# Attention over an adjacency matrix: where the reciprocals of the softmax sums are turned

## The chip, the cores and the metric

The kernel runs on one core of a Trainium2 chip. The metric is device time in microseconds (us). The engines that matter are TensorE (PE; its weight loads stand apart as PEld), VectorE (DVE), ScalarE (ACT), GpSimd (POOL) and the DMA queue of SyncE (SP). Each runs its own list of instructions in order, and they meet at semaphores.

## The reference

```python
def reference(x, adj, Wq, Wk, Wv, Wo):           # x [8, 1024, 512], adj [8, 1024, 1024], f32
    h = maximum(layernorm(x), 0)
    q, k, v = split_heads(h @ Wq.T), split_heads(h @ Wk.T), split_heads(h @ Wv.T)   # 16 heads of 32
    a = einsum('bhnd,bhmd->bhnm', q, k) * 512**-0.5 + (adj + adj)[:, None]
    a = where(any(a != 0, axis=-1), a, -inf)
    p = softmax(a, axis=-1)                       # nan -> 0
    o = einsum('bhnm,bhmd->bhnd', p, v)
    return x + merge_heads(o) @ Wo.T
```

## The kernel before

The 8 batches run one after the other. The 16 heads of a batch are 4 groups of HPG = 4 heads of HD = 32 columns, and the 1024 rows are 8 tiles of 128. A unit `u` is one head on one tile: 128 of a batch, 1024 in all. Eight units, two tiles by four heads of one group, make a product `n`: the multiplication by V, so there are 128 products. The main loop runs over slots `u`, on every engine with its own list for the slot.

In an ordinary slot TensorE computes the scores of a unit three ahead (L718), turns the 128x1024 probabilities of unit `u` by eight transposes into two PSUM banks (`turn_probs`, L728), four to a bank, and does a part of a "piece". VectorE takes the scores out of PSUM, adds adj and finds the maximum (`bias_and_max`, L970), and copies the second bank of turned probabilities to `probT` (`copy_turned`, L980); ScalarE does the exponential with its row sum (L884) and copies the first bank (L893). The second four transposes of unit `u+1` wait until the second bank has been copied (`s_copy[1]`). Pieces are all the rest that TensorE has to do: projections of K and Q (L781), of V (L792), the output projection (L820), turns of a LayerNorm tile (L808) and the sums "z" and "zt". `schedule()` writes out by hand in which slots of a batch each piece runs.

A slot whose `u` is a multiple of 8 is that of a product. VectorE does two `bias_and_max` there, and none in the next slot. On TensorE `times_v` (L743, 64 matmuls) multiplies the eight units' turned probabilities by V into `heads_out`, a half of PSUM bank 6, in which partition h * 32 + d is column d of head h. `copy_turned` of this slot waits for `times_v` (`s_pv`), as it overwrites a chunk that `times_v` reads.

The row sums of the softmax lie the other way: one column for each of the eight units, one partition for each row. So the reciprocals have to be turned. VectorE's `reciprocals(n)` (L993 to L1002) makes them in five small operations: the reciprocal, two operands for the test whether a row is all zero, the test, and the product, which it writes as `rec_rep`, each of the eight columns repeated 32 times. TensorE turns `rec_rep` by two transposes (`turn_rec`, L753) into `rec_out`, the other half of bank 6, behind `times_v`; ScalarE copies that to `o_norm` (`copy_rec`, L923), and VectorE multiplies it with `heads_out` (`normalise`, L1047). GpSimd then splits `o_norm` into two parts (L664, L666).

VectorE's list for a product's slot is: pieces to evacuate, two `bias_and_max`, the sums of adj over rows in the first four products of a batch (`adj_sums`, L987), `reciprocals`, in 56 of the products the statistics of a row tile for the next batch's LayerNorm (`tile_stats`, `tile_mean`, L1014 and L1018), `copy_turned`, `normalise`.

GpSimd adds up each of the eight adj tiles of a batch ahead of `adj_sums`: 1024 columns to 512 (L603), to 256 (L606) and to 128 (L610, the `leaf`), and VectorE reduces the leaves of two tiles at once, 128x256 to 128x2.

Of the kernel before, what the change touches and what calls it, by code (L numbers as in the profile page):

```python
# [28 lines left out]
P = 128  # L29
# [9 lines left out]
U = G * UPG  # L39
PAIR = 2 * HPG  # L40
NP = U // PAIR
LEAF = 128
DEEP = 4
ADJ_AHEAD = 2
RAWS = 2
# [139 lines left out]
def adj_attention_block(nc, x, adj, wq, wk, wv, wo, y):  # L185
    with ExitStack() as ctx:
        def sb(name, shape, dt=F32):
            return ctx.enter_context(nc.sbuf_tensor(name, shape, dt))
# [41 lines left out]
        half_sum = sb("half_sum", [P, PAIR])  # L230
        nonzero = sb("nonzero", [P, PAIR])
        rec_sum = sb("rec_sum", [P, PAIR])
        rec_rep = sb("rec_rep", [P, PAIR, HD])
        row_sum = sb("row_sum", [P, 2, PAIR])
        row_stats = sb("row_stats", [P, 6 + 6 * NT])
# [5 lines left out]
        ps = ctx.enter_context(nc.psum_tensor("ps", [P, 8, HALF], F32))  # L241
        side_bank = ps[:, 7, :]
        x_end = [x_ln[:, 0, :], x_ln[:, 1, :], x_res[:, 0, :], x_res[:, 1, :]]
        heads_out, rec_out = ps[:, 6, 0:2 * P], ps[:, 6, 2 * P:4 * P]


        s_zero, s_ident = sem("ident_zeroed"), sem("ident_ready")
# [22 lines left out]
        s_turn = sem("probs_turned")  # L270
        s_copy = [sem("first_half_copied"), sem("second_half_copied")]
        s_rec, s_rstep = sem("rec_ready"), sem("rec_step")
        s_rt, s_rc = sem("rec_turned"), sem("rec_copied")
        s_pv1, s_pv = sem("first_chunks_read"), sem("heads_ready")
        s_norm, s_ohi, s_olo = sem("o_norm_ready"), sem("o_hi_ready"), sem("o_lo_ready")
        s_ost = sem("o_stored")
# [296 lines left out]
        def _(pool):  # L573
# [23 lines left out]
            def sum_adj(b, t):  # L597

                k = b * NT + t
                pool.wait_ge(s_adj[t % 2], 16 * (b * (G * NT // 2) + t // 2 + 1))  # L600
                if k:
                    pool.wait_ge(s_leaf, k)
                pool.tensor_tensor(tree[:], adj_sb[:, t % 2, 0:512], adj_sb[:, t % 2, 512:1024],  # L603
                                   ALU.add).then_inc(s_tree1, 1)
                pool.wait_ge(s_tree1, k + 1)
                pool.tensor_tensor(tree[:, 0:256], tree[:, 0:256], tree[:, 256:512], ALU.add).then_inc(s_tree2, 1)  # L606
                pool.wait_ge(s_tree2, k + 1)
                if k >= 2:
                    pool.wait_ge(s_adjsum, k // 2)
                pool.tensor_tensor(leaf[:, t % 2, :], tree[:, 0:128], tree[:, 128:256], ALU.add).then_inc(s_leaf, 1)  # L610

            def head_sums(n, g):

# [85 lines left out]
        def _(pe):  # L699
# [32 lines left out]
            def times_v(n):  # L732

                g = n // 4
                if n:
                    pe.wait_ge(s_norm, n)
                pe.wait_ge(s_copy[0], PAIR * (n + 1))
                pe.wait_ge(s_copy[1], PAIR * (n + 1))
                if n % (NP // VH) == 0:
                    pe.wait_ge(s_evac, NUMBER["v", n // (NP // VH), NT // TPV - 1] + 1)  # L740
                for c in range(MC):
                    for h in range(HPG):
                        mm = pe.matmul(ps[h * HD:(h + 1) * HD, 6, 0:2 * P],  # L743
                                       v_sb[:, g // 2 % VH, c, (g % 2) * P + h * HD:(g % 2) * P + (h + 1) * HD],
                                       probT[:, h, c, :], start=(c == 0), stop=(c == MC - 1))
                    if c == MC // 2 - 1:
                        mm.then_inc(s_pv1, 1)
                mm.then_inc(s_pv, 1)

            def turn_rec(n):  # L750
                pe.wait_ge(s_rec, n + 1)
                for j in range(2):
                    mm = pe.transpose(rec_out[:, j * P:(j + 1) * P],  # L753
                                      rec_rep[:, j * HPG:(j + 1) * HPG].rearrange("p h d -> p (h d)"), ident[:])
                mm.then_inc(s_rt, 1)

            def piece(n, part, parts, kind, g, i):

# [99 lines left out]
            for u in range(UNITS + TAIL):  # L858
                ahead, further = scores_in(u)
                for w in ahead:  # L860
                    scores(w)
                for w in units_of([u]):
                    turn_probs(w)
                for w in further:
                    scores(w)
                for n in product_at(0, u):
                    times_v(n)
                for n, part, parts, kind, g, i in parts_at(u):
                    if kind == "z":
                        piece(n, part, parts, kind, g, i)  # L870
                for n in product_at(0, u):
                    turn_rec(n)
                for n, part, parts, kind, g, i in parts_at(u):
                    if kind != "z":
                        piece(n, part, parts, kind, g, i)


        @block.scalar
        def _(act):
# [36 lines left out]
                else:  # L916
                    act.activation(whole, bank_of(n), ACT.Relu).then_inc(s_evac, 1)  # L917

            def copy_rec(n):
                act.wait_ge(s_rt, n + 1)  # L920
                if n:
                    act.wait_ge(s_olo, n)
                act.copy(o_norm[:], rec_out).then_inc(s_rc, 1)  # L923

            def first_hi(j, kind, i):

                act.wait_ge(s_ft, j + 1)
# [18 lines left out]
            for u in range(UNITS + TAIL):  # L946
                for n, kind, g, i in finished_at(u - 1):
                    evacuate(n, kind, g, i)
                if not beside_product(u - 1):
                    for w in units_of([u + 2]):  # L950
                        probs(w)
                if beside_product(u):
                    for w in units_of([u + 3]):
                        probs(w)
                for w in units_of([u]):
                    copy_turned(w)
                for n in product_at(0, u):
                    copy_rec(n)


        @block.vector
        def _(dve):
# [26 lines left out]
            def reciprocals(n):  # L989
# [9 lines left out]
                dve.scalar_tensor_tensor(nonzero[:], half_sum[:], 0.0, nonzero[:], ALU.not_equal, ALU.max  # L999
                                         ).then_inc(s_rstep, 1)  # L1000
                dve.wait_ge(s_rstep, n * 4 + 4)
                dve.tensor_tensor(rec_rep[:], nonzero[:].unsqueeze(2).to_broadcast([P, PAIR, HD]),  # L1002
                                  rec_sum[:].unsqueeze(2).to_broadcast([P, PAIR, HD]), ALU.mult).then_inc(s_rec, 1)

            def tile_stats(xb, t):

# [36 lines left out]
            def normalise(n):  # L1043

                dve.wait_ge(s_pv, n + 1)
                dve.wait_ge(s_rc, n + 1)
                dve.tensor_tensor(o_norm[:], heads_out, o_norm[:], ALU.mult).then_inc(s_norm, 1)  # L1047

            dve.memset(head_mask[:], 0.0).then_inc(s_mask, 1)
            dve.wait_ge(s_mask, 1)  # L1050
# [28 lines left out]
            for u in range(UNITS + TAIL):  # L1079
                b, ub = divmod(u, U)  # L1080
                ahead, further = scores_in(u)
                for n, kind, g, i in finished_at(u - 1):
                    evacuate(n, kind, g, i)
                for w in ahead:
                    bias_and_max(w)
                for w in further:
                    bias_and_max(w)
                for n in product_at(0, u):
                    if n % NP < NT // 2:
                        adj_sums(n // NP, n % NP)  # L1090
                    reciprocals(n)
                for xb, t in stats_at(u):
                    tile_stats(xb, t)
                    tile_mean(xb, t)
                for w in units_of([u]):
                    copy_turned(w)
                for n in product_at(0, u):
                    normalise(n)
                if ub == RSTD_AT and b + 1 < B:
                    rstd_guess(b + 1)  # L1100
            for n, kind, g, i in finished_at(UNITS + TAIL - 1):
# [20 lines left out]
```

## Time and profile before

| | |
|---|---|
| median of 3 runs | 2727.86 us (2725.84 to 2730.02) |
| profiled execution | 2730.09 us, its span 2727.9 us |
| PE busy | 2690.8 us, 99% |
| DVE busy | 2191.1 us, 80% |
| ACT busy | 1997.0 us, 73% |
| POOL busy | 735.4 us, 27% |
| granted TensorE clock, mean | 0.998 of 2.4 GHz |
| L743 (times_v) | 8192 matmuls |
| L728 (turns of the probabilities) | 8192 transposes |
| L753 (turns of the reciprocals) | 256 transposes, mean 301 ns |
| L923 (their copy) | 128 times, mean 372 ns |

The times of the profile are of one execution. A matmul's length includes its way through the array, so several overlap, and their starts tell what one costs; the same holds in part for VectorE, whose operations can start before the one ahead has ended.

### The profile page before, as it was taken

How to read it: one execution, taken by the hardware profiler on the slowest of the kernel's cores; microseconds unless marked ns; L12 is line 12 of the kernel's file. 1: busy time of each engine (PE TensorE's matmuls, PEld its weight loads, DVE VectorE, ACT ScalarE, POOL GpSimd, SP SyncE). 2: the span in 40 equal slices, each digit the busy share in tenths (PEclk: the TensorE clock that was granted, in tenths of full speed). 3: DMA queues.
4: the chain of work that ended last, by engine and by line, in shares of the span. 5: the costliest groups of instructions: out<-in, count | busy, mean ns of one | idle time of the engine just before them, and what ended most of it. 6: DMA issues, size and time to landing. Idle time of an engine off the chain costs nothing.

```text
span 2727.9 us, 60139 instructions
## 1 busy us (share of the span) xinstructions
PE 2690.8 (99%) x23168; PEld 2161.1 (79%) x23168; DVE 2191.1 (80%) x4149; ACT 1997.0 (73%) x3577; POOL 735.4 (27%) x1062
## 2 busy tenths in 40 slices
PE   7999999999999999999999999999999999999998
PEld 6787787878878888788788788888887888878776
DVE  5888878877788788888788878888878888787785
ACT  5777877777777777777777777777777777777774
POOL 3313224122232223322132232323224132241100
PEclk9999999999999999999999999999999999999999
DMA  6966467696576955769557695667866677666672
GB/s 207 289 176 197 137 180 207 174 247 178 177 214 174 245 169 174 214 182 245 175 167 208 196 241 158 185 193 216 211 177 192 180 223 203 174 182 177 182 191 70
DMA packets 269978, 524.55 MB, mean 192 GB/s; under 512 B 21376, under 2 KB 109440, under 8 KB 267648
## 3 DMA queue, kind: packets, MB, share of 16 engines
q1 hardware_dynamic: 269696, 520.70, 67.8%
q8 instruction: 187, 3.06, 0.5%
q14 instruction: 95, 0.78, 0.1%
HBM read 399.51 MB, written 121.11 MB: 191 GB/s over the span
## 4 chain that ended last, share of the span: by engine, by line
PE 95%; ACT 2%; DVE 1%; DMA 1%; issue 1%; SPq 0%; POOL 0%; POOLq 0%; DVEq 0%
PE ps L728 32%; PE ps L743 17%; PE ps L718 16%; PE ps L781 13%; PE ps L792 7%; PE ps L820 7%; PE ps L753 2%; ACT prob L884 1%; PE ps L808 1%; DMA q_stack<-q_split 0%; PE ps L799 0%; PE ps L844 0%; ACT probT L893 0%; DVE prob L970 0%; DVE probT L980 0%
## 5 line engine op out<-in xcount | busy, mean ns | idle before, releaser
L970 DVE CUSTOM_DVE_ANT_0 prob<-ps,adj_sb 128x1024 f32<-128x1024 f32 x1024 | 1252.0, 1223 | 274.2 <-PE ps L718 261.6
L884 ACT ACTIVATE prob<-prob,neg_max 128x1024 f32<-128x1024 f32 x1024 | 1181.2, 1154 | 132.9 <-DVE neg_max L970 131.9
L728 PEld LDWEIGHTS ps<-ident,prob 128*128 128x128 f32 x8192 | 942.9, 140 | 174.2 <-issue 38.8
L728 PE MATMUL ps<-ident,prob 128*128 128x128 f32 x8192 | 1069.7, 273 | 10.0 <-ACT probT L893 4.5
L980 DVE COPY probT<-ps 128x512 f32<-128x512 f32 x1024 | 703.9, 687 | 197.5 <-PE ps L743 129.5
L893 ACT COPY probT<-ps 128x512 f32<-128x512 f32 x1024 | 598.9, 585 | 229.3 <-PE ps L728 130.2
L718 PE MATMUL ps<-k_stack,q_stack 128*128 128x512 f32 x2048 | 660.6, 404 | 2.5 <-DMA q_stack<-q_split 1.6
L743 PE MATMUL ps<-probT,v_sb 128*32 128x256 f32 x8192 | 468.6, 381 | 0.0
L781 PE MATMUL ps<-hT_hi,w_proj 128*128 128x512 f32 x1024 | 439.9, 434 | 0.0
L743 PEld LDWEIGHTS ps<-probT,v_sb 128*32 128x32 f32 x8192 | 253.1, 110 | 200.2 <-issue 46.4
L718 PEld LDWEIGHTS ps<-k_stack,q_stack 128*128 128x128 f32 x2048 | 355.5, 189 | 60.4 <-DVE neg_max L970 4.6
L792 PE MATMUL ps<-w_v,hT_hi 128*128 128x256 f32 x1024 | 219.6, 295 | 0.0
L781 PEld LDWEIGHTS ps<-hT_hi,w_proj 128*128 128x128 f32 x1024 | 193.1, 189 | 21.9
L664 POOL CAST o_hl<-o_norm 128x256 fp32r<-128x256 f32 x120 | 47.9, 399 | 586.7 <-DVE o_norm L1047 492.3
L781 PE MATMUL ps<-hT_lo,w_proj 128*128 128x512 f32 x512 | 200.6, 392 | 0.0
L820 PE MATMUL ps<-w_out,o_in 128*128 128x512 f32 x672 | 197.2, 415 | 0.0
L884 ACT ACTIVATION_READ_ACCUMULATOR prob<-prob,neg_max 128x1 f32 x1024 | 194.4, 190 | 0.0
L923 ACT COPY o_norm<-ps 128x256 f32<-128x256 f32 x128 | 47.7, 372 | 196.4 <-PE ps L753 196.4
L792 PEld LDWEIGHTS ps<-w_v,hT_hi 128*128 128x128 f32 x1024 | 167.7, 191 | 0.0
L792 PE MATMUL ps<-w_v,hT_lo 128*128 128x256 f32 x512 | 147.1, 287 | 0.0
L639 POOL CAST hT_hi<-raw 128x512 fp32r<-128x512 f32 x56 | 34.3, 612 | 405.2 <-ACT raw L917 405.2
L820 PEld LDWEIGHTS ps<-w_out,o_in 128*128 128x128 f32 x672 | 113.6, 189 | 15.1
(89 smaller groups left out, 1762.2 us busy)
## 6 DMA issues: line engine op xcount, KB each, us to landing
adj_sb<-in_adj SPq DMA_DIRECT2D x256, 512.0 KB, 4.3
q_stack<-q_split SPq DMA_DIRECT2D x252, 256.0 KB, 6.3
k_stack<-k_split SPq DMA_DIRECT2D x124, 512.0 KB, 8.6
k_split<-kf SPq DMA_DIRECT2D x63, 512.0 KB, 5.5
q_split<-qf SPq DMA_DIRECT2D x63, 512.0 KB, 6.8
w_proj<-w_split SPq DMA_DIRECT2D x62, 512.0 KB, 5.2
o_split<-o_hl SPq DMA_DIRECT2D x120, 256.0 KB, 6.9
x_ln<-in_x SPq DMA_DIRECT2D x116, 256.0 KB, 6.3
```

The source lines that it names most:

```text
L664: pool.tensor_copy(hi, o_norm[:]).then_inc(s_ohi, 1)
L718: mm = pe.matmul(ps[:, 2 * (u % 2) + half, :], q_stack[:, h, t * P:(t + 1) * P], k_stack[:, g % 2, h, half * HALF:(half + 1) * HALF], star ...
L728: mm = pe.transpose(ps[:, 4 + half, c * P:(c + 1) * P], prob[:, u % DEEP, (4 * half + c) * P:(4 * half + c + 1) * P], ident[:])
L743: mm = pe.matmul(ps[h * HD:(h + 1) * HD, 6, 0:2 * P], v_sb[:, g // 2 % VH, c, (g % 2) * P + h * HD:(g % 2) * P + (h + 1) * HD], probT[:, h ...
L753: mm = pe.transpose(rec_out[:, j * P:(j + 1) * P], rec_rep[:, j * HPG:(j + 1) * HPG].rearrange("p h d -> p (h d)"), ident[:])
L781: mm = pe.matmul(bank, w_proj[:, which, pw, c, :], hT[ph][:, c, i * HALF:(i + 1) * HALF], start=(k == 0), stop=(k == len(steps) - 1))
L792: mm = pe.matmul(bank[:, j * VW:(j + 1) * VW], hT[ph][:, c, rows], w_v[:, pw, c, :], start=(k % len(steps) == 0), stop=(k % len(steps) == ...
L820: mm = pe.matmul(bank, heads, w_out[:, pw, c, :], start=(k == 0), stop=(k == len(steps) - 1))
L884: act.activation(prob[:, u % DEEP, :], prob[:, u % DEEP, :], ACT.Exp, bias=neg_max[:, n % 2, u % PAIR:u % PAIR + 1], scale=-1.0, accum_out ...
L893: act.copy(probT[:, h, 0:4, (t % 2) * P:(t % 2 + 1) * P], ps[:, 4, :].rearrange("p (c n) -> p c n", n=P)).then_inc(s_copy[0], 1)
L970: dve.tensor_tensor_reduce(prob[:, u % DEEP, :], ps[:, 2 * (u % 2):2 * (u % 2) + 2, :].rearrange("p h m -> p (h m)"), adj_sb[:, tile % 2, ...
L980: dve.tensor_copy(probT[:, h, 4:8, (t % 2) * P:(t % 2 + 1) * P], ps[:, 5, :].rearrange("p (c n) -> p c n", n=P)).then_inc(s_copy[1], 1)
```

## The change

TensorE no longer turns the reciprocals, and ScalarE no longer copies them. `reciprocals` ends with a 128x8 product `rec_one` in place of the repeated `rec_rep`. A new VectorE function `turn_rec` follows it at once. It makes sixteen copies of 32 partitions by two columns, which bring column h of each tile from partition group j to partition group h, column j (`rec_moved`); then one `transpose` of 32x32 blocks reads each of the eight columns of `rec_moved` 32 times over and writes `rec_rep` in the layout of `heads_out`. `normalise` reads `rec_rep` from there, and itself waits until GpSimd has read the last `o_norm`. The bank's half `rec_out` is gone, and all of a slot's pieces come behind `times_v` in their own order.

The statistics stand behind `normalise` in VectorE's list. GpSimd's tree goes on to leaves of 16 columns, by steps of 256, 128, 64 and 32, so that VectorE reduces 128x32 to 128x2.

```diff
-LEAF = 128
+LEAF = 16
+TREE = (256, 128, 64, 32)
...
-                pool.tensor_tensor(tree[:, 0:256], tree[:, 0:256], tree[:, 256:512], ALU.add).then_inc(s_tree2, 1)
-                pool.wait_ge(s_tree2, k + 1)
+                for step, w in enumerate(TREE):
+                    if step:
+                        pool.wait_ge(s_tree2, len(TREE) * k + step)
+                    pool.tensor_tensor(tree[:, 0:w], tree[:, 0:w], tree[:, w:2 * w], ALU.add).then_inc(s_tree2, 1)
+                pool.wait_ge(s_tree2, len(TREE) * (k + 1))
...
-            def turn_rec(n):
-                pe.wait_ge(s_rec, n + 1)
-                for j in range(2):
-                    mm = pe.transpose(rec_out[:, j * P:(j + 1) * P],
-                                      rec_rep[:, j * HPG:(j + 1) * HPG].rearrange("p h d -> p (h d)"), ident[:])
-                mm.then_inc(s_rt, 1)
...
-            def copy_rec(n):
-                act.wait_ge(s_rt, n + 1)
-                if n:
-                    act.wait_ge(s_olo, n)
-                act.copy(o_norm[:], rec_out).then_inc(s_rc, 1)
...
-                dve.tensor_tensor(rec_rep[:], nonzero[:].unsqueeze(2).to_broadcast([P, PAIR, HD]),
-                                  rec_sum[:].unsqueeze(2).to_broadcast([P, PAIR, HD]), ALU.mult).then_inc(s_rec, 1)
+                dve.tensor_tensor(rec_one[:], nonzero[:], rec_sum[:], ALU.mult).then_inc(s_rec, 1)
+
+            def turn_rec(n):
+
+                one = rec_one[:].rearrange("p (t h) -> p t h", h=HPG)
+                moved = rec_moved[:].rearrange("p (t j) -> p t j", j=ROWS4)
+                dve.wait_ge(s_rec, n + 1)
+                if n:
+                    dve.wait_ge(s_rt, n)
+                for h in range(HPG):
+                    for j in range(ROWS4):
+                        dve.tensor_copy(moved[h * HD:(h + 1) * HD, :, j], one[j * HD:(j + 1) * HD, :, h]).then_inc(s_moved, 1)
+                dve.wait_ge(s_moved, PAIR * 2 * (n + 1))
+                if n:
+                    dve.wait_ge(s_norm, n)
+                dve.transpose(rec_rep[:], rec_moved[:].unsqueeze(2).to_broadcast([P, PAIR, HD])).then_inc(s_rt, 1)
...
                 dve.wait_ge(s_pv, n + 1)
-                dve.wait_ge(s_rc, n + 1)
-                dve.tensor_tensor(o_norm[:], heads_out, o_norm[:], ALU.mult).then_inc(s_norm, 1)
+                dve.wait_ge(s_rt, n + 1)
+                if n:
+                    dve.wait_ge(s_olo, n)
+                dve.tensor_tensor(o_norm[:], heads_out, rec_rep[:].rearrange("p a n -> p (a n)"), ALU.mult
+                                  ).then_inc(s_norm, 1)
...
                     reciprocals(n)
-                for xb, t in stats_at(u):
-                    tile_stats(xb, t)
-                    tile_mean(xb, t)
+                    turn_rec(n)
                 for w in units_of([u]):
                     copy_turned(w)
                 for n in product_at(0, u):
                     normalise(n)
+                for xb, t in stats_at(u):
+                    tile_stats(xb, t)
+                    tile_mean(xb, t)
```

## Rows read from the trace of the kernel before

**Rows 1.** The page, busy us (share of the span) xinstructions.
```profile
PE 2690.8 (99%) x23168; PEld 2161.1 (79%) x23168; DVE 2191.1 (80%) x4149; ACT 1997.0 (73%) x3577; POOL 735.4 (27%) x1062
```

**Rows 2.** The waits: engine, line, for whom; us in total, times, longest.
```profile
DVE probT L980 <- PE ps L743: 129.5, 119, 1.6
...
POOL leaf L610 <- DVE adj_sum L987: 118.4, 24, 14.9
...
PEld ps L728 <- DVE probT L980: 4.7, 12, 0.5
```

**Rows 3.** The timeline of VectorE, a product's slot: start us, us, instruction [idle before].
```profile
1318.91 0.20 DVE L993 RECIPROCAL rec_sum<-row_sum 128x8 f32<-128x8 f32 x1
1319.02 0.12 DVE L994 TENSOR_SCALAR nonzero<-neg_max 128x8 f32<-128x8 f32 x1
1319.05 0.16 DVE L996 TENSOR_TENSOR half_sum<-a_sum,adj_sum 128x8 f32<-128x8 f32 x1
1319.24 0.17 DVE L999 SCALAR_TENSOR_TENSOR nonzero<-half_sum,nonzero 128x8 f32<-128x8 f32 x1
1319.44 0.42 DVE L1002 TENSOR_TENSOR rec_rep<-nonzero,rec_sum 128x256 f32<-128x256 f32 x1
1321.45 0.69 DVE L980 COPY probT<-ps 128x512 f32<-128x512 f32 x1 [1.58 <-PE ps L743]
```

**Rows 4.** The timeline of TensorE, the same slot.
```profile
1321.24 0.44 PE L753 MATMUL ps<-ident,rec_rep 128*128 128x128 f32 x2
1321.43 0.47 PE L781 MATMUL ps<-hT_hi,w_proj 128*128 128x512 f32 x1
...
1322.21 1.03 PE L728 MATMUL ps<-ident,prob 128*128 128x128 f32 x8
```

**Rows 5.** The timeline, a slot with a LayerNorm tile (cut after five transposes).
```profile
249.19 0.69 DVE L980 COPY probT<-ps 128x512 f32<-128x512 f32 x1 [1.58 <-PE ps L743]
...
249.69 0.71 PE L728 MATMUL ps<-ident,prob 128*128 128x128 f32 x5
```

**Rows 6.** The timeline, a slot with a V piece (cut after one transpose).
```profile
383.24 0.69 DVE L980 COPY probT<-ps 128x512 f32<-128x512 f32 x1 [0.76 <-PE ps L743]
...
384.74 0.27 PE L728 MATMUL ps<-ident,prob 128*128 128x128 f32 x1
```

**Rows 7.** The timeline, a slot of the last batch with no piece.
```profile
2570.44 0.69 DVE L980 COPY probT<-ps 128x512 f32<-128x512 f32 x1 [1.58 <-PE ps L743]
...
2571.18 0.20 PEld L728 LDWEIGHTS ps<-ident,prob 128*128 128x128 f32 x2 [0.32 <-DVE probT L980]
```

**Rows 8.** The line of the casts (ns min/median/max, first and last start us), and their timeline.
```profile
L1074 DVE CAST q_stack<-qf x8: 419/420/424, 36.6 to 39.8; 32x512 fp32r<-32x512 f32 x8
...
36.64 3.58 DVE L1074 CAST q_stack<-qf 32x512 fp32r<-32x512 f32 x8 [3.51 <-POOL qf L643]
```

**Rows 9.** Groups by line and shape: xcount | busy us, mean ns | idle before.
```profile
L606 POOL TENSOR_TENSOR tree<-tree 128x256 f32<-128x256 f32 x64 | 47.4, 741 | 5.0
...
L1018 DVE BATCH_NORM_AGGREGATE row_stats<-row_stats 128x2 f32<-128x6 f32 x64 | 11.6, 182 | 2.2
```

**Rows 10.** The timeline of VectorE at the start: memsets of 32 partitions.
```profile
0.95 0.40 DVE L1052 MEMSET head_mask<- 32x1 f32 x4
```

**Rows 11.** The timeline of VectorE, a slot with sums of adj and statistics.
```profile
1069.36 0.41 DVE L987 TENSOR_REDUCE adj_sum<-leaf 128x2 f32<-128x256 f32 x1
...
1070.43 0.42 DVE L1002 TENSOR_TENSOR rec_rep<-nonzero,rec_sum 128x256 f32<-128x256 f32 x1
1070.78 0.69 DVE L1014 BATCH_NORM_STATS2 row_stats<-x_ln 128x6 f32<-128x512 f32 x1
```

**Rows 12.** A slot in which GpSimd is at work, its timeline; L994's group of 128.
```profile
226.19 1.29 POOL L643 TENSOR_TENSOR qf<-raw,qf 128x512 fp32r<-128x512 f32 x1
...
226.34 1.17 DVE L994 TENSOR_SCALAR nonzero<-neg_max 128x8 f32<-128x8 f32 x1
...
L994 DVE TENSOR_SCALAR nonzero<-neg_max 128x8 f32<-128x8 f32 x128 | 21.7, 170 | 0.0
```

More of the change, by code:

```diff
@@ L232, in adj_attention_block @@
         rec_sum = sb("rec_sum", [P, PAIR])
+        rec_one = sb("rec_one", [P, PAIR])
+        rec_moved = sb("rec_moved", [P, PAIR])
         rec_rep = sb("rec_rep", [P, PAIR, HD])
@@ L243, in adj_attention_block @@
         x_end = [x_ln[:, 0, :], x_ln[:, 1, :], x_res[:, 0, :], x_res[:, 1, :]]
-        heads_out, rec_out = ps[:, 6, 0:2 * P], ps[:, 6, 2 * P:4 * P]
+        heads_out = ps[:, 6, 0:2 * P]
         s_zero, s_ident = sem("ident_zeroed"), sem("ident_ready")
@@ L272, in adj_attention_block @@
         s_rec, s_rstep = sem("rec_ready"), sem("rec_step")
-        s_rt, s_rc = sem("rec_turned"), sem("rec_copied")
+        s_moved, s_rt = sem("rec_moved_to_heads"), sem("rec_turned")
         s_pv1, s_pv = sem("first_chunks_read"), sem("heads_ready")
@@ L605, in sum_adj @@
                 pool.wait_ge(s_tree1, k + 1)
-                pool.tensor_tensor(tree[:, 0:256], tree[:, 0:256], tree[:, 256:512], ALU.add).then_inc(s_tree2, 1)
-                pool.wait_ge(s_tree2, k + 1)
+                for step, w in enumerate(TREE):
[3 more added lines that the diff above has]
+                pool.wait_ge(s_tree2, len(TREE) * (k + 1))
                 if k >= 2:
                     pool.wait_ge(s_adjsum, k // 2)
-                pool.tensor_tensor(leaf[:, t % 2, :], tree[:, 0:128], tree[:, 128:256], ALU.add).then_inc(s_leaf, 1)
+                pool.tensor_tensor(leaf[:, t % 2, :], tree[:, 0:LEAF], tree[:, LEAF:2 * LEAF], ALU.add).then_inc(s_leaf, 1)
             def head_sums(n, g):
@@ L742, in times_v @@
                     for h in range(HPG):
-                        mm = pe.matmul(ps[h * HD:(h + 1) * HD, 6, 0:2 * P],
+                        mm = pe.matmul(heads_out[h * HD:(h + 1) * HD, :],
                                        v_sb[:, g // 2 % VH, c, (g % 2) * P + h * HD:(g % 2) * P + (h + 1) * HD],
@@ L868, in _ @@
                 for n, part, parts, kind, g, i in parts_at(u):
[L869 to L875, printed above, removed]
+                    piece(n, part, parts, kind, g, i)
         @block.scalar
@@ L956, in _ @@
                     copy_turned(w)
-                for n in product_at(0, u):
-                    copy_rec(n)
         @block.vector
```

## The prediction

> **What bounds the kernel now.** I read the page's busy line first: TensorE is busy for 2690.8 of 2727.9 us, the next engine, VectorE, for 80% [rows 1]. So time is won by taking instructions from TensorE, and lost wherever TensorE is made to stand. I read next who waits for whom. TensorE's weight loads wait for the VectorE copy of the turned probabilities only 12 times, 4.7 us in all; VectorE waits for TensorE at the same copy 119 times, 129.5 us [rows 2]. That copy (L980) is the link between the two engines in the slot of a product. It cannot start before times_v has ended, since it overwrites the chunk of probT that times_v reads, and TensorE cannot do the second half of the next unit's turns before it has ended, since they overwrite the bank that it reads.
>
> The timeline of one such slot gives the sizes [rows 3]. VectorE's burst begins with L993 at 1318.91, as the second bias_and_max ends. rec_rep starts 0.53 us later and takes 0.42; then VectorE stands until 1321.45. From the burst's start to the copy there are 2.54 us, and this is all the room that the change has.
>
> How late the copy may be is read on TensorE. Its turns are 0.11 us apart (eight in 1.03 us, of which one matmul's own length is 0.27), so the second half begins 0.44 us after the first. In the same slot the turns start at 1322.21 [rows 4], the second half at 1322.65, and the copy has ended at 1322.14: 0.51 us. Where only the transposes of a LayerNorm tile, or nothing, lie beside the product it is 249.69 + 0.44 − 249.88 = 0.25 us [rows 5]; where a V piece lies there, 384.74 + 0.44 − 383.93 = 1.25 us [rows 6]. Where TensorE does wait for the copy, its next weight load starts 0.05 us after the copy's end (2571.18 against 2571.13) [rows 7], so the cover is 0.05 less: 0.46, 0.20 and 1.20. The schedule gives a batch of 16 products eight slots of the first kind (offsets 8, 16, 24, 32, 48, 56, 104, 112), seven of the second (40, 64 to 96, 120) and one of the third (0): 8 × 0.46 + 7 × 0.20 + 1.20 = 6.28 us a batch, 50.2 in eight, and 49 in the 127 slots that a unit still follows (the first batch has no product at offset 0).
>
> **The change, part by part.** *The turns leave TensorE.* The L753 pair starts at 1321.24 and the next matmul at 1321.43 [rows 4], and two turns at their spacing are 0.22. So a product saves 0.19 to 0.22 us, 128 of them 24 to 28. This is a gain only where TensorE doesn't wait for the copy.
>
> *ScalarE loses the copy of rec_out.* I cost this at nothing, both ways: it is busy for 73% [rows 1], and in a slot where TensorE is to wait for VectorE, time won on ScalarE moves nothing.
>
> *VectorE's chain.* rec_one replaces rec_rep: 8 columns instead of 256, as L996, 0.16 us, and 0.03 us until what waits for it starts, the gap between L996 and L999 [rows 3]. Then sixteen copies of 32 partitions by two columns, one instruction each. The trace has no such copy. Its nearest row is the eight L1074 casts at the start: 32 partitions, SBUF to SBUF, and in the same order of partitions (four with one output group, the input group changing each time). They take 0.42 us each and all eight 3.58 [rows 8], so they start (3.58 − 0.42) / 7 = 0.451 us apart: none starts before the one ahead has ended, and 0.03 us go by between. Operations whose groups don't change do overlap: L993, L994 and L996 start 0.11 and 0.03 us apart and are 0.20, 0.12 and 0.16 long [rows 3]. A copy of two columns lasts less than a cast of 512; the small operations that read SBUF last from 0.16 (L996) to 0.18 us (L1018) [rows 9]. I take 0.155 + 0.03 = 0.185 us from copy to copy. Bounds: above, 0.18 + 0.03 = 0.21; below, if they overlap as L993 to L996 do, the mean of 0.11 and 0.03, 0.07. Between lie the four memsets of 32 partitions, whose output group changes: four in 0.40 us, about 0.11 apart, with nothing to read [rows 10]. The casts are nearest, being copies that read SBUF.
>
> The Trainium skill, "VectorE: DVE Perf Modes", section "Two Vector instructions with no wait between them", states that an instruction whose input or output starts in another group of 32 partitions than the last one's is held until all earlier ones have finished; this is what the 0.451 us of the casts show [rows 8], and it speaks against this change. The same page's section on the TRN2 errata prices an SBUF copy at 58 cycles and its columns: an estimate by it is 60 cycles at 0.96 GHz, 0.06 us, or 1.0 us for sixteen; by that figure the first rival below comes true.
>
> So the copies take 15 × 0.185 + 0.155 = 2.93 us, and 0.035 pass until the transpose behind s_moved starts. The block transpose has 256 columns, as rec_rep had; the operation behind that one, with no wait between, starts 0.35 us after it (1070.43 to 1070.78) [rows 11]. I take 0.36. Bounds: 0.32, and 0.62 at half the rate.
>
> Sum from the burst's start: 0.53 + 0.19 + 2.97 + 0.36 = 4.05 us against 2.54: the copy starts 1.51 us late. Nothing on VectorE hides this, as the burst is one chain and the copy stands behind it in the queue.
>
> *The adjacency sums.* In 32 slots (offsets 8 to 32 of a batch) L987 goes ahead, and rec_rep comes 1.07 us after the start (1069.36 to 1070.43) [rows 11] instead of 0.53. The reduce now has 32 columns rather than 256, so it falls from 0.41 to about L996's 0.16 us: 0.25 saved, 0.29 still added, 1.80 us late. At offset 32 no leaf of GpSimd's runs beside it, and I take 0.2 us off: 1.60 late in eight of the 32.
>
> *GpSimd's longer tree* adds steps of 128, 64 and 32 columns and shortens the leaf: below the 0.74 us of 256 columns [rows 9] each, rather 0.8 us for a tile, 51 us over 64 tiles, on an engine busy 27% [rows 1]. VectorE has no wait for its leaves; GpSimd waits for the sums, 118.4 us [rows 2]. Nothing. But where a GpSimd operation runs beside the burst, a VectorE operation can wait for its end: L994 takes 1.17 us instead of 0.12 while L643 is on; its mean of 0.17 over 128 [rows 12] says 0.05 × 128 = 6.5 us, hidden until now by the 1.58 us of idle time, bare from now on.
>
> *The statistics* (0.69 [rows 11] and 0.18) go behind normalise. In 56 product slots they push the next unit's copy: it can start 1.15 us after the late copy's end instead of 0.7, and ends at 1.8; TensorE wants it after four turns, three matmuls, two scores and four turns, at 2.06. Hidden, by 0.25 us; without the three matmuls it would cost 0.4 in the slot, which is left to the range.
>
> **The sum.** Lateness 95 × 1.51 + 24 × 1.80 + 8 × 1.60 = 199.5 us; less the cover of 49; plus 6.5 of GpSimd's: +157 us. The TensorE time saved doesn't come off, as TensorE waits in all these slots. The profiled execution took 2730.1 us (span 2727.9), so 2887; it lies 2.2 us above the median of the three runs, so **2885 us** against 2727.9, 5.8% slower.
>
> **The rivals.** *The copies overlap, and the change is faster.* At 0.07 us from start to start the chain is 0.53 + 0.19 + 1.2 + 0.36 = 2.3 us, inside the 2.54; the copy is on time and TensorE keeps what the turns took: 25 us, 2703 us. For it: the overlap in rows 3. Against: no cast overlaps in rows 8. It decides at about 0.10 us a copy.
>
> *The copies are held but short*, at the memsets' 0.11 us: the chain is 0.53 + 0.19 + 1.84 + 0.36 = 2.92 us, 0.38 late in plain slots, 0.67 and 0.47 with sums: 95 × 0.38 + 24 × 0.67 + 8 × 0.47 + 6.5 − 49 = +13, and 4 more as the seven V slots give back no more than their turns: +17, 2745 us. Against: a memset reads nothing.
>
> *It does not come to bear*: what TensorE saves and the lateness cancel, at 0.10 us a copy: 2728 us.
>
> **How the numbers follow.** Held at the casts' price 0.77, held but short 0.07, cancelling 0.03, overlapping 0.13. The first case's own range goes from 0.155 us a copy (no gap: 16 × 0.03 × 127 = 61 us less, 2824) to 0.21 (51 more, 2936); the transpose at half rate alone would add 33. The whole range takes in the second case at its lower end: 2745 to 2936. Left out are the overlapping and the cancelling case and a part of the tail. A difference under 0.2% (5.5 us) can't be told from none: faster 0.13, the same 0.03, slower 0.84.
>
> **What would show it.** In the profile after, the sixteen copies should stand some 0.185 us apart, 2.9 us in a row, with a transpose of near 0.42; VectorE's wait for times_v at L980 should be all but gone, and the weight loads of L728 should wait for that copy about 127 times, some 150 us in all, with TensorE's busy share near 93%. If the copies stand under 0.10 us apart, the forecast is wrong and the first rival right; if they stand as forecast and TensorE still doesn't wait, my reading of the cover is wrong.

## The result, and the profile after

| | before | after |
|---|---|---|
| median | 2727.95 us (2725.84 to 2730.02) | 2925.23 us (2915.28 to 2927.79) |
| profiled execution, span | 2730.09 us, 2727.9 us | 2927.11 us, 2925.3 us |
| granted TensorE clock, mean | 0.998 | 0.992 |

The change makes the kernel slower: ratio 1.0714, 95% interval 1.0691 to 1.0738, +197 us. Forecast were 2885 us and a range of 2745 to 2936. The direction and the place came out, and so did the chain that makes the copy late; the size was 40 us short, as two terms behind that chain were too small (below).

The page after, its busy line (as [rows 1]) and its chain by line:

```profile
PE 2705.5 (92%) x22912; PEld 2148.5 (73%) x22912; DVE 2507.7 (86%) x6325; ACT 1955.4 (67%) x3449; POOL 783.4 (27%) x1254
...
PE ps L734 28%; PE ps L724 15%; DVE rec_moved L998 11%; PE ps L780 11%; DVE prob L955 8%; PE ps L791 6%; PE ps L819 5%; DVE probT L965 3%; DVE rec_rep L1002 2%; DVE rec_one L987 1%; DVE nonzero L984 1%; DVE x_res L1036 1%; ACT prob L877 1%; PE ps L843 1%; DVE rec_sum L978 0%
```

TensorE is no longer busy all the time, and the copies (L998) stand on the chain of the work that ended last, with 11%. The waits, after; these lines answer to [rows 2] (L734 was L728, L965 was L980):

```profile
PEld ps L734 <- DVE probT L965: 219.0, 145, 2.8
PE ps L734 <- DVE probT L965: 185.2, 137, 2.5
...
POOL leaf L616 <- DVE adj_sum L972: 74.4, 24, 13.1
...
DVE probT L965 <- PE ps L734: 36.7, 81, 1.8
```

The link has turned round. VectorE's wait for times_v, 129.5 us before, is gone from the list, and TensorE now waits for VectorE's copy at the second half of the turns, 137 times and 185 us; its weight loads wait 145 times and 219 us, where the forecast had about 127 times and some 150. The slot of [rows 3] and [rows 4], VectorE and then TensorE (start us, us, instruction [idle before]):

```profile
1425.26 0.20 DVE L978 RECIPROCAL rec_sum<-row_sum 128x8 f32<-128x8 f32 x1
...
1425.80 0.17 DVE L987 TENSOR_TENSOR rec_one<-nonzero,rec_sum 128x8 f32<-128x8 f32 x1
1426.00 3.03 DVE L998 COPY rec_moved<-rec_one 32x2 f32<-32x2 f32 x16
1429.07 0.45 DVE L1002 STREAM_TRANSPOSE rec_rep<-rec_moved 128x256 f32<-128x256 f32 x1
1429.43 0.65 DVE L965 COPY probT<-ps 128x512 f32<-128x512 f32 x1
```

```profile
1428.39 0.60 PE L734 MATMUL ps<-ident,prob 128*128 128x128 f32 x4
1430.14 0.66 PE L734 MATMUL ps<-ident,prob 128*128 128x128 f32 x4 [1.15 <-DVE probT L965]
```

From the burst's start to the copy there are now 4.17 us instead of 2.54. TensorE does the first four turns and stands 1.15 us before the other four, which were one run of eight in [rows 4]. The sixteen copies take 3.03 us; one is 0.16 long, so they start 0.191 us apart.

### The profile page after: what moved, and what is told of

It is laid out like the page before. It is cut to its first block, busy times and chain, and to the rows that moved or that the text cites. A ratio compares the mean times of both kernels' runs of the same rounds, so it can differ in the third digit from the quotient of the medians.

```text
span 2925.3 us, 61994 instructions
## 1 busy us (share of the span) xinstructions
PE 2705.5 (92%) x22912; PEld 2148.5 (73%) x22912; DVE 2507.7 (86%) x6325; ACT 1955.4 (67%) x3449; POOL 783.4 (27%) x1254
## 3 DMA queue, kind: packets, MB, share of 16 engines
q8 instruction: 185, 3.03, 0.4%
## 4 chain that ended last, share of the span: by engine, by line
PE 66%; DVE 28%; issue 4%; ACT 1%; DMA 0%; DVEq 0%; SPq 0%; POOL 0%; POOLq 0%
PE ps L734 28%; PE ps L724 15%; DVE rec_moved L998 11%; PE ps L780 11%; DVE prob L955 8%; PE ps L791 6%; PE ps L819 5%; DVE probT L965 3%; DVE rec_rep L1002 2%; DVE rec_one L987 1%; DVE nonzero L984 1%; DVE x_res L1036 1%; ACT prob L877 1%; PE ps L843 1%; DVE rec_sum L978 0%
## 5 line engine op out<-in xcount | busy, mean ns | idle before, releaser
L734 PE MATMUL ps<-ident,prob 128*128 128x128 f32 x8192 | 1107.7, 276 | 192.9 <-DVE probT L965 185.2
L734 PEld LDWEIGHTS ps<-ident,prob 128*128 128x128 f32 x8192 | 947.3, 141 | 400.1 <-DVE probT L965 219.0
L965 DVE COPY probT<-ps 128x512 f32<-128x512 f32 x1024 | 697.2, 681 | 36.9 <-PE ps L734 36.7
L998 DVE COPY rec_moved<-rec_one 32x2 f32<-32x2 f32 x2048 | 337.6, 165 | 64.7 <-DVE rec_one L987 0.3
L819 PE MATMUL ps<-w_out,o_in 128*128 128x512 f32 x672 | 198.8, 418 | 0.0
L645 POOL CAST kf<-raw 128x512 fp32r<-128x512 f32 x63 | 38.5, 611 | 324.5 <-ACT raw L906 266.4
```

The lines of the kernel that those rows point to most:

```text
L645: pool.tensor_copy(hi, whole).then_inc(s_hi, 1)
L734: mm = pe.transpose(ps[:, 4 + half, c * P:(c + 1) * P], prob[:, u % DEEP, (4 * half + c) * P:(4 * half + c + 1) * P], ident[:])
L819: mm = pe.matmul(bank, heads, w_out[:, pw, c, :], start=(k == 0), stop=(k == len(steps) - 1))
L965: dve.tensor_copy(probT[:, h, 4:8, (t % 2) * P:(t % 2 + 1) * P], ps[:, 5, :].rearrange("p (c n) -> p c n", n=P)).then_inc(s_copy[1], 1)
L998: dve.tensor_copy(moved[h * HD:(h + 1) * HD, :, j], one[j * HD:(j + 1) * HD, :, h]).then_inc(s_moved, 1)
```

## The experiments

All times are medians, and each ratio is against runs of the kernel before on the same chip.

| run | median us | ratio (95% interval) |
|---|---|---|
| same_group | 2733.2 | 1.0019 (1.0009 to 1.0028) |
| one_copy | 2704.9 | 0.9913 (0.9898 to 0.9928) |
| eight_copies | 2725.6 | 0.9992 (0.9982 to 1.0001) |
| tree_and_late_stats | 2732.4 | 1.0016 (1.0006 to 1.0025) |
| turn_after_copy | 3263.7 | 1.1964 (1.1943 to 1.1986) |
| scalar_copies | 2814.6 | 1.0316 (1.0299 to 1.0333) |
| split_copies | 2739.2 | 1.0041 (1.0028 to 1.0054) |
| split_four_twelve | 2756.1 | 1.0103 (1.0088 to 1.0118) |
| gpsimd_copies | 2730.1 | 1.0007 (0.9998 to 1.0017) |
| gpsimd_spread | 2732.2 | 1.0018 (1.0010 to 1.0027) |
| gpsimd_next | 2755.3 | 1.0100 (1.0084 to 1.0115) |
| gpsimd_by_slot | 2714.0 | 0.9948 (0.9935 to 0.9962) |

### Is it the partition group, or the copy itself?

```diff
-                for h in range(HPG):
-                    for j in range(ROWS4):
-                        dve.tensor_copy(moved[h * HD:(h + 1) * HD, :, j], one[j * HD:(j + 1) * HD, :, h]).then_inc(s_moved, 1)
+                for j in range(ROWS4):
+                    for h in range(HPG):
+                        dve.tensor_copy(moved[j * HD:(j + 1) * HD, :, h], one[j * HD:(j + 1) * HD, :, h]).then_inc(s_moved, 1)
```

> The changed kernel with its sixteen copies of 32 partitions by two columns, but each copy reads and writes in one and the same group of partitions, four in a row in the same group; the columns that it moves are other ones, so the reciprocals are not turned rightly. The number of instructions, their size and their semaphores are as in the changed kernel. Theory (a VectorE operation that reads or writes another partition group than the one before waits for its end): only 3 of the 15 steps change the group; the others should start 0.03 to 0.11 us apart, sixteen copies in about 1.3 us instead of 2.87, the chain in some 2.5 us, no wait on TensorE: 2700 to 2720 us. Rival (a copy of two columns costs 0.19 us in itself, whatever its group): 0.19 us apart as before, 2915 to 2930 us.

The timeline of VectorE in that run, the copies and what follows:

```profile
1342.17 1.58 DVE L998 COPY rec_moved<-rec_one 32x2 f32<-32x2 f32 x16
1343.79 0.45 DVE L1002 STREAM_TRANSPOSE rec_rep<-rec_moved 128x256 f32<-128x256 f32 x1
```

The same number of copies, of the same size, with the same semaphores, takes 1.58 us instead of 3.03. Of the 15 steps three change the group, and the starts of the single copies show both prices in this one run: 0.18 us at each of the three, 0.07 us at the others. So the rival falls: 0.07 us is the price within a group, and 0.18 to 0.19 with a change of group. The page "VectorE: DVE Perf Modes" of the Trainium skill states in the section "Two Vector instructions with no wait between them" that an instruction which changes the group starts only when every earlier one has finished. This pair of runs agrees: with the change a copy of 0.16 us is followed 0.19 us later, without it one of 0.15 us after 0.07. The estimate of 0.06 us, from the same page's section on the TRN2 errata in the Trainium skill, comes near the step between copies that stay in their group; for the others the measured 0.19 decides.

The time itself, 2733.2 us, missed the 2700 to 2720 that I wrote, and TensorE did wait for the copy, 35 times and 22.4 us. Most of this is what GpSimd does to the burst (below), which I had left out: the products at three of a batch's sixteen offsets, 24, 56 and 64, take 21 of the 29 us by which the profiled execution is longer than that of the next run.

### Are the copies the whole loss?

```diff
-                for h in range(HPG):
-                    for j in range(ROWS4):
-                        dve.tensor_copy(moved[...], one[...]).then_inc(s_moved, 1)
-                dve.wait_ge(s_moved, PAIR * 2 * (n + 1))
+                dve.tensor_copy(rec_moved[:], rec_one[:]).then_inc(s_moved, 1)
+                dve.wait_ge(s_moved, n + 1)
```

> The changed kernel with one 128x8 copy in place of the sixteen; the reciprocals are not moved between the partition groups, which is left out. The block transpose stays. Theory (the sixteen copies are the whole loss, and what TensorE saves shows once they are gone): chain 0.53 + 0.19 + 0.19 + 0.37 = 1.3 us, the copy of the probabilities on time, TensorE 0.19 to 0.25 us shorter in each of 128 products: 2699 to 2708 us. Rival (the two turns on TensorE were hidden anyway): 2724 to 2730 us. Rival (the transpose or the late statistics carry part of the loss): above 2730 us.

2704.9 us, 23 us less than before, 0.18 us a product: what the two turns took of TensorE in [rows 4]. Once the copies are gone the gain is there, and transpose and late statistics cost nothing that shows beside it. In the waits of that run TensorE stands for the copy only 12 times, 3.0 us; before it was 7 times, 1.5 us:

```profile
DVE probT L965 <- PE ps L749: 129.0, 122, 1.2
...
PE ps L734 <- DVE probT L965: 3.0, 12, 0.3
```

### A chain against a room, or VectorE's load?

```diff
-                for h in range(HPG):
+                for h in range(HPG // 2):
...
-                dve.wait_ge(s_moved, PAIR * 2 * (n + 1))
+                dve.wait_ge(s_moved, PAIR * (n + 1))
```

> The changed kernel with the first eight of its sixteen copies (two of the four heads of a group; the other half of the moved reciprocals is left at one). Theory (a chain against a room of 2.54 us): the chain falls from 4.17 by 8 x 0.191 to 2.64 us, 0.10 us late, less than the cover in every kind of slot, so TensorE hardly waits and keeps most of its saving: 2700 to 2725 us. Rival (the loss goes with VectorE's load, each copy costs its share): about half of the loss of 197, 2815 to 2840 us.

2725.6 us, 0.6 above what the theory gave and far from half the loss. It is a threshold: the first eight copies cost 21 us against the run with one, the next eight 200. Most of the 21 us has another cause. Compared product by product with the run with one copy, three of a batch's sixteen products, at offsets 24, 56 and 64, lose 22 us in all (11.6, 4.0 and 6.4), and the other thirteen together 3.5.

The cause stands in the changed kernel's own trace, at offset 24, VectorE and GpSimd:

```profile
466.20 0.49 DVE L987 TENSOR_TENSOR rec_one<-nonzero,rec_sum 128x8 f32<-128x8 f32 x1
466.72 4.00 DVE L998 COPY rec_moved<-rec_one 32x2 f32<-32x2 f32 x16
```

```profile
466.06 0.61 POOL L645 CAST kf<-raw 128x512 fp32r<-128x512 f32 x1
466.75 1.28 POOL L649 TENSOR_TENSOR kf<-raw,kf 128x512 fp32r<-128x512 f32 x1
```

Sixteen copies take 4.00 us here and not 3.03, for one of them waits until GpSimd's L649 has ended, as L994 did in [rows 12]. Over the changed kernel the copy comes more than 0.03 us later than 4.17 after the burst's start in 28 slots, 21.6 us in all.

### The other parts of the change, alone

```diff
+TREE = (256, 128, 64, 32)
...
-                for xb, t in stats_at(u): ...
                 for w in units_of([u]):
                     copy_turned(w)
                 for n in product_at(0, u):
                     normalise(n)
+                for xb, t in stats_at(u): ...
```

> The kernel before with two parts of the change alone: GpSimd's tree down to leaves of 16 columns, and the statistics behind normalise; the reciprocals are turned by TensorE as before. Theory (both lie in idle time): 2724 to 2732 us. Rival (the late statistics push the next unit's copy and cost some of the 197 us): 56 slots by 0.4 us and more, from 2750 us.

2732.4 us: 4.3 more than before, just over my bound and below the 5.5 us that I called telling. It is no part of the 197 us worth a name. Most of it is the late statistics: compared product by product, 3.2 us stand at offset 40, 0.46 in each of the seven batches that have statistics to make. They push the next unit's copy there, and the turns stop half way:

```profile
487.33 0.66 PE L732 MATMUL ps<-ident,prob 128*128 128x128 f32 x4 [0.24 <-DVE probT L984]
```

This is the 0.4 us in such a slot that the prediction left to its range.

### Another place in VectorE's list

```diff
                     reciprocals(n)
-                    turn_rec(n)
                 for w in units_of([u]):
                     copy_turned(w)
                 for n in product_at(0, u):
+                    turn_rec(n)
                     normalise(n)
```

> The changed kernel with its turn (copies and transpose) behind the copy of the probabilities instead of ahead of it, on VectorE. Theory (a chain against a room): the copy of the product's slot is on time, but the 3.5 us of the turn, 0.33 of normalise and in 56 slots 0.8 of statistics now stand in front of the next unit's copy, which has about 1.1 us of room and 0.65 of cover: some 1.9 us late a product, 2.7 with statistics: 2960 to 3020 us, more than the changed kernel. Rival (it is enough that the copy of the product's slot isn't behind the turn): 2705 to 2760 us.

3263.7 us. The direction is the theory's and the rival falls: behind the copy the turn is in the way of the next one. But I was 240 us short. The run's mean granted clock was 0.937, and its timeline of TensorE shows why:

```profile
1512.04 0.60 PE L734 MATMUL ps<-ident,prob 128*128 128x128 f32 x4
1516.14 0.66 PE L734 MATMUL ps<-ident,prob 128*128 128x128 f32 x4 [3.50 <-DVE probT L965]
1516.55 1.75 PE L819 MATMUL ps<-w_out,o_in 128*128 128x512 f32 x4
...
1518.95 1.70 PE L734 MATMUL ps<-ident,prob 128*128 128x128 f32 x8
1520.41 1.17 PE L819 MATMUL ps<-w_out,o_in 128*128 128x512 f32 x4
1521.42 0.63 PE L724 MATMUL ps<-k_stack,q_stack 128*128 128x512 f32 x2
1521.88 1.04 PE L734 MATMUL ps<-ident,prob 128*128 128x128 f32 x8
```

After a stop of 3.5 us the four matmuls of L819 take 1.75 us and the eight turns 1.70, where they take 1.17 and 1.04 once the clock is back. A mean of 0.937 between the levels 1 and 0.5 means that 12.6% of the span, 411 us, ran at half speed. That costs at most half of it, 206 us. TensorE's waits for the copy themselves are longer too, 366.3 us in 136 times, 2.7 on the mean where I wrote 1.9, and 2.7 only with statistics; which operation I had too short was not followed.

### Can the copies be made elsewhere?

TensorE's 23 us are worth having if the sixteen copies find a place. First ScalarE, behind its own copy in the product's slot:

```diff
+                for n in product_at(0, u):
+                    move_rec(n)              # on ScalarE: the same sixteen copies
...
+                for n in product_at(1, u):   # on VectorE
+                    turn_rec(n)              # the block transpose
+                    normalise(n)
```

> The sixteen copies made by ScalarE, behind its copy of the probabilities in the product's slot; transpose and normalise one slot later in VectorE's list, the statistics again ahead of the copy. ScalarE's eight 32-partition casts at the start of the kernel before stood 0.64 us apart for 512 columns; I take 0.21 us a copy, 3.4 us, from 1.0 us ahead of where times_v ends. Theory (a chain against a room): ScalarE has about 2.5 us free there, so its copy of the next unit comes 0.9 us late, nearly covered by the 0.8 us that TensorE doesn't need it: 2705 to 2735 us, and no wait of TensorE for VectorE's copy. Rival (the copies cost as much on any engine): 2850 us and more.

2814.6 us: both theories missed. A ScalarE copy takes 0.19 us and they start 0.216 apart, 3.44 us in all. TensorE's waits for VectorE's copy are back at 12 and 3.0 us, as the theory had it, but ScalarE's pieces of the next slot, queued behind the copies, come late:

```profile
L921 ACT COPY rec_moved<-rec_one 32x2 f32<-32x2 f32 x2048 | 393.6, 192 | 51.3 <-DVE rec_one L1000 4.6
...
PE ps L819 <- ACT raw L910: 34.8, 24, 1.5
PE ps L803 <- ACT z_heads L899: 32.2, 24, 1.9
PE ps L734 <- ACT probT L886: 21.5, 66, 1.6
```

I had counted the room in front of ScalarE's next copy and not the evacuations that stand ahead of it in its list. Then both engines share:

```diff
-                for h in range(HPG):         # VectorE: four or eight of sixteen
+                for h in range(HPG // 2):    # in the other run: range(1)
...
+                for h in range(HPG // 2, HPG):   # ScalarE: the rest
```

> Eight copies on VectorE ahead of the copy of the probabilities, eight on ScalarE behind its own; the statistics behind the copy; transpose and normalise in the next slot. Theory: VectorE's chain is 0.53 + 0.19 + 8 x 0.191 = 2.25 us, inside the room of 2.54, ScalarE's 1.7 inside its 2.5; only the GpSimd operations that hold VectorE's copies up (21 us in the changed kernel, 28 slots) show in part: 2702 to 2718 us. Rival (total load of VectorE): 2740 us and more.

> As the run with eight copies on either engine, with four on VectorE and twelve on ScalarE. Theory: VectorE's chain is 1.5 us, so that even a GpSimd operation of 1.3 us in front of a copy leaves it nearly in time; ScalarE's twelve take some 2.6 us, as long as it is free: 2700 to 2712 us, the shortest of these. Rival (ScalarE is the later one): longer than the run with eight and eight, TensorE's transposes waiting for ScalarE's copy.

2739.2 and 2756.1 us, both above their theories: the more ScalarE has, the longer. The first lies 0.8 us below its rival's 2740, but VectorE's total load isn't what decides, as the run that leaves VectorE less is the slower one. The second run's rival, ScalarE late, holds: TensorE waits 16.8 and 14.7 us for ScalarE's pieces (L820, L804) and 9.2 us for its copy of the probabilities. In the first run TensorE still waits for VectorE's copy 29 times, 14.3 us, 1.2 us at the longest: GpSimd holds up eight copies as it does sixteen. What the rest of its 34 us above the run with one copy is was not followed.

Then GpSimd, 27% busy in [rows 1]. It waits for each copy before the next one, 0.24 us apart, 3.8 us in all:

```diff
+            def move_rec(n):                 # on GpSimd
+                pool.tensor_copy(rec_own[:], rec_one[:]).then_inc(s_own, 1)
+                pool.wait_ge(s_own, n + 1)
+                for h in range(HPG):
+                    for j in range(ROWS4):
+                        pool.tensor_copy(moved[...], one[...]).then_inc(s_moved, 1)
+                        pool.wait_ge(s_moved, PAIR * 2 * n + h * ROWS4 + j + 1)
...
+                for n in product_at(2, u):   # gpsimd_next: 1; gpsimd_spread: turn_rec 1, normalise 2
+                    turn_rec(n)
+                    normalise(n)
```

> The sixteen copies made by GpSimd, each waiting for the one before (a 128x8 copy of its own ahead of them); transpose and normalise stand two slots later in VectorE's list, the statistics again ahead of the copy of the probabilities. Theory (the loss is the place of the copies in VectorE's chain): VectorE's chain is 0.53 + 0.17 us, TensorE doesn't wait there; GpSimd needs some 17 x 0.27 = 4.6 us a product, and is busy 27% + 20%: 2700 to 2712 us if nothing waits for it. Rival (GpSimd's list, now held up by each product, hands on the splits too late): above 2728 us, with TensorE waiting for what GpSimd makes.

> As the run in which GpSimd makes the copies, with the transpose one slot after the product's and normalise two slots after it, each behind the copy of the probabilities, instead of both two slots after. In that run TensorE gave back 18.2 and 4.7 us in the first two steps from unit to unit of a product, lost 59.7 in the third and got 26 to 30 of them back: transpose and normalise stood in front of the next bias_and_max there, and GpSimd had been done some 3 us before. Theory (place in VectorE's queue): the transpose falls into the 0.46 us in which VectorE waits for the scores, normalise costs 0.33 in front of a bias_and_max that waits 0.2 anyway: 2703 to 2712 us, about 23 us faster than before. Rival (GpSimd itself, by its port or its queue, costs what TensorE saves): 2725 to 2732 us as in that run.

> As the run in which GpSimd makes the copies, with transpose and normalise both one slot after the product's. GpSimd's copies end about when VectorE's copy of that slot does; transpose and normalise then make the next bias_and_max 0.25 us late, less than the cover behind it. Theory: 2703 to 2714 us. Rival (VectorE now waits for GpSimd's last copy, which the adjacency sums and splits push back in some slots): 2715 to 2735 us, with VectorE waiting for GpSimd's copies.

2730.1, 2732.2 and 2755.3 us. None reached what the theory gave, the last not even its rival's range, and for two reasons. With both operations two slots later, VectorE's next bias_and_max starts 0.6 us late, and TensorE stands before the copy behind it; VectorE, then TensorE's weight loads:

```profile
1342.90 0.44 DVE L1012 STREAM_TRANSPOSE rec_rep<-rec_moved 128x256 f32<-128x256 f32 x1
1343.78 0.42 DVE L1058 TENSOR_TENSOR o_norm<-ps,rec_rep 128x256 f32<-128x256 f32 x1 [0.44 <-issue]
1344.12 1.21 DVE L973 CUSTOM_DVE_ANT_0 prob<-ps,adj_sb 128x1024 f32<-128x1024 f32 x1
```

```profile
1346.00 0.42 PEld L752 LDWEIGHTS ps<-ident,prob 128*128 128x128 f32 x4 [0.62 <-DVE probT L983]
```

With the transpose one slot later, VectorE stands before it until GpSimd's last copy, above all at offsets 24 and 64; the waits of gpsimd_spread:

```profile
DVE rec_rep L1012 <- POOL rec_moved L673: 38.8, 72, 4.2
```

Product by product the two places complement each other, and a version that takes the better one for each follows:

```diff
+LATE_TURNS, LATE_NORMS = (24, 40, 56, 64, 120), (24, 56)
...
+                for slot in (1, 2, 3):
+                    for n in product_at(slot, u):
+                        at = PAIR * (n + 1) % U
+                        if slot == (2 if at in LATE_TURNS else 1):
+                            turn_rec(n)
+                        if slot == (3 if at in LATE_NORMS else 2):
+                            normalise(n)
```

> As the run in which GpSimd makes the copies and transpose and normalise stand one and two slots after the product's, with another place for five of a batch's sixteen products, where GpSimd was done later than VectorE's copy of that slot (by 0.16 to 1.6 us, offsets 24, 40, 56, 64, 120): there the transpose stands two slots after, normalise two (three at offsets 24 and 56). Taken from the two runs that had either place for all products, product by product: 16 us less than the kernel before, 2712 us, range 2706 to 2722. Theory (TensorE's saving is 0.14 to 0.2 us a product, and shows where neither VectorE nor GpSimd is late in its queue). Rival (the sum over products doesn't add up, as what one product gains the next gives back): 2726 to 2733 us.

2714.0 us, ratio 0.9948 (0.9935 to 0.9962): 0.5% faster than the kernel before, and near the 2712 us that I wrote. A plain slot of it on VectorE, and GpSimd's group of copies:

```profile
1329.37 0.17 DVE L1006 TENSOR_TENSOR rec_one<-nonzero,rec_sum 128x8 f32<-128x8 f32 x1
1331.37 0.69 DVE L984 COPY probT<-ps 128x512 f32<-128x512 f32 x1 [1.83 <-PE ps L768]
1333.04 0.69 DVE L984 COPY probT<-ps 128x512 f32<-128x512 f32 x1 [0.97 <-PE ps L753]
1333.71 0.45 DVE L1013 STREAM_TRANSPOSE rec_rep<-rec_moved 128x256 f32<-128x256 f32 x1
1334.19 1.23 DVE L974 CUSTOM_DVE_ANT_0 prob<-ps,adj_sb 128x1024 f32<-128x1024 f32 x1
...
L674 POOL COPY rec_moved<-rec_one 32x2 f32<-32x2 f32 x2048 | 372.3, 182 | 124.7
```

VectorE waits for times_v again (1.83 us), and the transpose lies between a copy and the next bias_and_max. GpSimd's 372 us of copies stand beside the chain there. The run stays 9 us above the one with one copy, which leaves the moving out.

## Why the forecast came out, and where it fell short

**What bounds the kernel, and the link.** TensorE as the bound and L980 as the place where it can be made to stand held: the waits turned round exactly there.

**The price of a copy.** From the casts of [rows 8] I took 0.185 us; measured are 0.191. What the casts could not show, that this is the change of group and not the copy, same_group shows. The step from 0.185 to 0.191 and the transpose (0.37 until the next operation, for 0.36) make the chain 4.17 us instead of 4.05, the lateness 1.63 instead of 1.51.

**The adjacency sums** were mis-sized the other way. With 32 columns the reduce starts only 0.10 us before what follows it, not 0.29, since it overlaps with the reciprocal:

```profile
465.57 0.18 DVE L972 TENSOR_REDUCE adj_sum<-leaf 128x2 f32<-128x32 f32 x1
465.67 0.19 DVE L978 RECIPROCAL rec_sum<-row_sum 128x8 f32<-128x8 f32 x1
```

So lateness is 95 × 1.63 + 32 × 1.73 = 210 us where I had 199.5.

**The cover** was read rightly, in all three kinds of slot. With 1.63 us of lateness the three covers leave 1.17, 1.43 and 0.43 us. From the end of one times_v to the end of the next, a plain product takes 1.2 us more than before at offsets 48, 104 and 112, 1.3 to 1.5 more at 40, 72 to 96 and 120, and 0.47 more at 0 (medians over the batches). With 49 us taken off, 161 are left.

**GpSimd beside the burst** is the first term that failed: I carried over 6.5 us, what it had cost a burst of 0.5 us. The new burst is over three microseconds long and so meets more of GpSimd's operations: 21.6 us.

**The clock** is the second, which I had not thought of at all. The mean granted clock fell from 0.998 to 0.992. Between the levels 1 and 0.5 that is 0.4% and 1.6% of the span, 11 and 47 us at half speed; the 36 us more cost up to 18. It falls at the longest stops. Between the start and the end of the changed kernel there are eleven stretches at half speed, every one at the end of a stop of TensorE of 1.8 us or more or at most 1.3 us behind it; eight of them are at offsets 24, 56 and 64, where GpSimd lengthens the chain, though of 24 stops of that length only these eleven have one. One of them (us, busy of PE, PEld, DVE, ACT and POOL, clock, DMA share, GB/s):

```profile
579.80:583.00 3.20, 0.99 (x8) 0.91 (x8) 2.58 (x10) 1.72 (x3) 0.52 (x2) 1.00 0.95 282
583.10:586.40 3.30, 3.30 (x17) 3.10 (x16) 2.36 (x5) 1.73 (x3) 1.27 (x2) 0.50 1.03 331
586.60:590.00 3.40, 3.40 (x29) 3.26 (x29) 1.84 (x3) 0.59 (x1) 0.00 (x0) 1.00 0.02 7
```

TensorE was busy for 0.99 of 3.2 us, then ran 17 matmuls in 3.3 us at half the clock, then 29 in 3.4 at the full one. No run took the clock's part away by itself, but the trace prices it. In the last batch the products at offsets 80, 88 and 96 each have such a stretch and take 3.2 us more than before; those at 72 and 104, with a stop of the same 1.89 us and no stretch, take 1.6 more. So a stretch costs 1.6 us beyond its stop, and eleven some 18. The executions on record agree: the one with a mean clock of 0.995 took 2915.3 us, those with 0.992 took 2927.1 and 2927.8. So 161 + 21.6 + 18 make some 200 us, and 197.0 were measured between the profiled executions.

**The parts costed at nothing**, the tree and the late statistics, cost 4 us by themselves, 3.2 of them the statistics at offset 40; the ScalarE copy's going brought nothing that shows.

**The rivals.** That the copies overlap fell, with 0.191 against 0.07 us, and that they are held but short with 0.191 against 0.11. The bound that I gave, about 0.10 us a copy, is what same_group met (0.095 on the mean). It came out near no change, as the case that cancels, but by other terms than mine: GpSimd's hold took most of what TensorE had saved.

## What to carry to other kernels

Read a VectorE burst as a chain against the room up to the next operation that the bounding engine waits for: below it more work is free, above it every 0.1 us comes back once per round. Copies of two columns between partition groups cost 0.19 us each here, against 0.07 within a group, because each waits for the one before; sixteen of them are not small. When work moves to an idle engine, count what stands behind it in that engine's list: of the places tried here the only one that paid was GpSimd, with the consumer put into a gap of VectorE slot by slot.

## What the runs showed of the hardware that I had not expected

The price of a change of partition group, with number, size and semaphores of the copies the same: 0.19 us from start to start against 0.07 (after, same_group). On ScalarE the same copies start 0.216 us apart; on GpSimd, each waiting for the one before, 0.24. A block transpose of 128x256 f32 on VectorE takes 0.45 us. And a single stop of TensorE can cost more than its length: behind some of 1.8 to 2.5 us in the changed kernel, and behind the one of 3.5 us shown above, the matmuls that followed ran at half the clock: 1.6 us more a time in the changed kernel, and up to 206 us in all in the run with the turn behind the copy.
